# Seventeen more projection tiles of the last layer computed ahead, thirteen of them beside the end of the third attention

### What does this kernel compute?

```python
h = h + _L1_attn_ref(_layernorm(h), L1_attn_w_qkv, L1_attn_w_out, L1_attn_b_out, L1_attn_scale)
x = _layernorm(h)                                # 64 images x 36 tokens x 192
pooled = x.mean(axis=1)
ck = relu(pooled @ w1.T) @ w2.T                  # 64 x 3072 scores
probs = softmax(ck)
_, idx = top_k(probs, 768)
mask = zeros_like(probs).at[b, idx].set(1.0)     # 768 of 3072 hidden units for each image
hidden = relu(einsum('btd,fd->btf', x, w_mfc) * mask[:, None, :])
h = h + einsum('btf,ef->bte', hidden, w_proj)
```

### What does the change do?

The tiles of units 0 to 3 that are computed early go from 67 to 84 of 96. Thirteen of them are now computed in the last iterations of the third attention: TensorE at places of `UP_PLACES` (iteration counted from the end, place in it), ScalarE's relu into a slot at places of `KEEP_PLACES`. The other 71 stay in selection, where each round still has two, and seven instead of three stand ahead of the first round's sum. Two thirds of the first weights are split earlier: the first third by GpSimd alone, the second by ScalarE (high) and GpSimd (low), once the last projection of the attention is done. The weights are held as three sets of tiles of a third each, the first two where the attention's weights were, and the room of selection's buffers moves (its scores share the room of `w2`). The GpSimd loop of the attention has one iteration more.

```diff
+    for g in range(-2, self.n + 1):                  # gpsimd, attention
...
+            if g == self.n - 3:
+                after(pool, s["Q"], nth(self.n - 1, self.q_per, self.q_per - 1))
+                after(pool, self.tail.s["xl"], 2 * (g - self.third - 3))
+                self.tail.high_first(pool)
+                self.tail.low(pool, 0)
+                pool.wait_ge(self.tail.s["low"], 2)
+            if g == self.n - 2:
+                after(pool, self.tail.s["xl"], 2 * (g - self.third - 3))
+                self.tail.low(pool, 1)
+                pool.wait_ge(self.tail.s["low"], 4)
...
+        def keep_tile(g, place):                     # scalar, attention
+            if self.tail and (g - self.n, place) in self.tail.KEEP_PLACES:
+                after(act, s["ss"], nth(self.n - 1, 2, 1))
+                self.tail.early_keep(act, self.tail.KEEP_PLACES.index((g - self.n, place)))
...
+            keep_tile(g, 0)                          # after copy_p(g - 1, 1)
             if this:
                 exps(g, 0)
...
+            keep_tile(g, 1)                          # after exps(g, 1)
...
+            keep_tile(g, 2)                          # after copy_o(g - 1, 1)
             if this:
                 exps(g, 2)
...
+            if g == self.n - 2:
+                after(act, s["Q"], nth(self.n - 1, self.q_per, self.q_per - 1))
+                self.tail.high(act, 1)
+            keep_tile(g, 3)
...
+        def tile(g, place):                          # tensor, attention
+            if self.tail and (g - self.n, place) in self.tail.UP_PLACES:
+                after(pe, s["Qev"], nth(self.n - 1, self.q_per, self.q_per - 1))
+                self.tail.early_up(pe, self.tail.UP_PLACES.index((g - self.n, place)))
...
+            tile(g, 0)                               # after scores(g, 0), turn_p(g - 1, 1)
...
+            tile(g, 1)                               # after values(g - 1, 0)
...
+            tile(g, 2)                               # after values(g - 1, last)
...
+            tile(g, 3)                               # after output(g - 1)
         for n in range(self.n + 4, self.x_turns):
             turn_x(n)
+            tile(self.n + 1, n - self.n - 4)
...
+    UP_PLACES = [(-2, 1), (-2, 2), (-2, 3), (-1, 0), (-1, 1), (-1, 2), (-1, 3), (0, 0), (0, 1), (0, 2), (0, 3), (1, 0), (1, 1)]
+    KEEP_PLACES = [(-2, 2), (-2, 3), (-1, 0), (-1, 1), (-1, 2), (-1, 3), (0, 0), (0, 1), (0, 2), (0, 3), (1, 0), (1, 1), (1, 2)]
+    BESIDE = len(UP_PLACES)
...
-        self.spilled = [m for m, (u, g0, n, t) in enumerate(self.order) if u < self.EARLY_UNITS and (t % 3 or u and t == HT // 2)]
+        self.spilled = [m for m, (u, g0, n, t) in enumerate(self.order) if u < self.EARLY_UNITS and t % 8]
...
+    def early_bank(self, j):
+        return self.bank[j % 2 if j < self.BESIDE else 3 + (j - self.BESIDE) % 3]
+
+    def early_up(self, pe, j):
+        s = self.s
+        u, g0, n, t = self.order[self.early[j]]
+        pe.wait_ge(s["low"], 2 * (t // self.THIRD + 1))
+        if j < self.BESIDE:
+            pe.wait_ge(s["xl"], 2 * (g0 + n))
+            if j >= 2:
+                pe.wait_ge(s["relu"], j - 1)
+        elif j >= self.BESIDE + 3:
+            pe.wait_ge(s["relu"], j - 2)
+        self.project_up(pe, self.early_bank(j), g0, n, t).then_inc(s["early"], 1)
...
+    def high_first(self, pool):
+        pool.wait_ge(self.loaded["rawU"], 96)
+        for m in range(2):
+            pool.tensor_copy(self.wu[0][2 * m][:, :], self.raw[0][m][:, :]).then_inc(self.s["high"], 1)
...
+        at0 = self.BESIDE                            # tensor_select, after the first layer's matmuls
+        self.early_up(pe, at0)
         pe.wait_ge(s["c1s"], 1)
...
+        self.early_up(pe, at0 + 1)                   # after the scores' matmuls
         pe.wait_ge(s["max"], self.half // 512 + 1)
         across(0, sm[:, 6:7], start=True, stop=True).then_inc(s["across"], 1)
-        early(0)
+        self.early_up(pe, at0 + 2)
+        self.early_up(pe, at0 + 3)
         pe.wait_ge(s["pre"], 2)
         across(1, sm[:, 14:15], start=True, stop=True).then_inc(s["across"], 1)
-        early(1)
-        early(2)
+        self.early_up(pe, at0 + 4)
+        self.early_up(pe, at0 + 5)
+        self.early_up(pe, at0 + 6)
         pe.wait_ge(s["padding"], 2)
         for n in range(self.BITS):
...
-            early(2 * n + 3)
-            early(2 * n + 4)
+            self.early_up(pe, at0 + 2 * n + 7)
+            self.early_up(pe, at0 + 2 * n + 8)
...
-        high(0)                                      # scalar_select
-        high(1)
+        at0 = self.BESIDE
+        self.early_keep(act, at0)
         act.wait_ge(s["pre"], 1)
...
-        high(2)
-        for j, m in enumerate(self.early):
+        for j in range(at0 + 1, len(self.early)):
+            self.early_keep(act, j)
+            if j == at0 + 3:
+                self.high(act, 2)
```

More of the change, by code:

```diff
@@ L138, in build_in @@
     B = Attention("B", shared, weights=wB, wout={"B": oB}, bias=None, image_of=image_of, row_of=row_of, loaded=loaded, **common)
-    F = FeedForward(nc, sem, Plan(region), Plan(shared.end), Plan(small_at), oD_at, bank, h, ident, ones, loaded, wD_at)
+    F = FeedForward(nc, sem, Plan(region), Plan(shared.end), Plan(small_at), oD_at, bank, h, ident, ones, loaded,
+                    Plan(wD_at))
     CD = Attention("CD", shared, weights={"C": splitC, "D": splitD}, wout={"C": oC, "D": oD},
@@ L167, in _ @@
         F.load(sp, ins)
+        F.spill(sp, 0, F.BESIDE)
         phase_end(sp, "D")
         F.load_weights(sp, ins)
-        F.spill(sp)
+        F.spill(sp, F.BESIDE, F.stores)
+        F.spilled_all(sp)
         F.store(sp, out, stored)
@@ L1151, in gpsimd @@
         second(2)
-        for g in range(-2, self.n):
+        for g in range(-2, self.n + 1):
             if self.tail:
@@ L1163, in gpsimd @@
             tail_lo(g - self.third - 4)
-        for f in range(GROUPS - 4, GROUPS):
+            if g == self.n - 3:
[8 more added lines that the diff above has]
+                pool.wait_ge(self.tail.s["low"], 4)
+        for f in range(GROUPS - 3, GROUPS):
             tail_lo(f)
@@ L1430, in scalar @@
                 roots(g + 2, 0)
+            if g == self.n - 2:
+                after(act, s["Q"], nth(self.n - 1, self.q_per, self.q_per - 1))
+                self.tail.high(act, 1)
+            keep_tile(g, 3)
         if self.tail:
             tail_root(GROUPS - 2)
+            keep_tile(self.n + 1, 0)
             copy_x(self.n + 4)
             copy_x(self.n + 5)
+            keep_tile(self.n + 1, 1)
             tail_root(GROUPS - 1)
             copy_x(self.n + 6)
+            keep_tile(self.n + 1, 2)
     def tensor(self, pe, ahead=None):
@@ L1697, with __init__ @@
     OUT = 2 * DIM
-    def __init__(self, nc, sem, plan, late, small, small_end, bank, h, ident, ones, loaded, above):
+    UP_PLACES = [(-2, 1), (-2, 2), (-2, 3), (-1, 0), (-1, 1), (-1, 2), (-1, 3), (0, 0), (0, 1), (0, 2), (0, 3), (1, 0), (1, 1)]
+    KEEP_PLACES = [(-2, 2), (-2, 3), (-1, 0), (-1, 1), (-1, 2), (-1, 3), (0, 0), (0, 1), (0, 2), (0, 3), (1, 0), (1, 1), (1, 2)]
+    BESIDE = len(UP_PLACES)
+    def __init__(self, nc, sem, plan, late, small, small_end, bank, h, ident, ones, loaded, weights):
         self.h, self.ident, self.bank, self.loaded = h, ident, bank, loaded
         two = range(2)
-        late_at, first_raw_at = late.at, small.at
+        late_at, first_raw_at, above = late.at, small.at, weights.at
         self.xh = late("f_xh", [128, 2, self.NT], F32R)
@@ L1727, in __init__ @@
         self.w2 = over("f_w2", [12, HID])
+        self.raw_at = over.at
         self.raw = [raw_of(small, 0), raw_of(over, 1)]
@@ L1732, in __init__ @@
         slot = lambda p, n: p(f"f_slot{n}", [128, unit])
[L1733 to L1741, removed]
+        again = Plan_at(late, late.at)
@@ L1742, in __init__ @@
+        self.p = again("f_p", [128, self.half])
+        self.scan = again("f_scan", [128, self.half])
+        again.at = self.raw_at
+        self.maskT = again("f_maskT", [128, HT, self.NI])
+        self.eq = again("f_eq", [128, self.half], BF16)
+        assert again.at <= above
+        up = lambda p, k: [p(f"f_wu{k}{n}", [128, third], F32R) for n in range(4)]
+        self.wu = [up(weights, 0), up(weights, 1), up(plan, 2)]
+        self.wd = plan("f_wd", [128, HT, self.OUT], F32R)
         at = plan.at
-        assert small.at <= at - 4 * 4 * HID, (small.at, at)
@@ L1744, in __init__ @@
         self.raw_down = plan("f_raw_down", [128, HT, DIM])
-        self.raw.append(raw_of(plan, 2))
+        self.raw.append([plan("f_raw20", [128, third]), weights("f_raw21", [128, third])])
         again = Plan_at(plan, at)
-        self.hid = [again(f"f_hid{n}", [128, self.UNIT * GT]) for n in range(4)]
-        self.hid_hi = [again(f"f_hid_hi{n}", [128, self.UNIT * GT], F32R) for n in range(4)]
```

(87 more changed lines are left out.)

### What does the profiler show before the change?

How to read it: one execution, slowest core, us unless ns; L and a number is a source line. 1 busy time by engine, 2 the same in 40 slices (tenths; PEclk the granted TensorE clock), 3 DMA queues, 4 the chain that set the end, 5 groups by cost and what they waited for, 6 DMA issues and landing times.

```text
span 1238.4 us, 26655 instructions
## 1 busy us (share of the span) xinstructions
PE 1154.8 (93%) x8874; PEld 1004.7 (81%) x8874; DVE 928.0 (75%) x2392; ACT 862.9 (70%) x3158; POOL 452.6 (37%) x477
## 2 busy tenths in 40 slices
PE   6998779988899999999999999999977998999998
PEld 3996657766788888888888888888865777999998
DVE  5668998886799999999877778887764887455433
ACT  2666877977788888888888888888854544444332
POOL 0001121123233443344334444444415302888754
PEclk9999998999899999999999999999977999999999
DMA  9402002000000000000030000000004442344100
GB/s 372 156 1 78 1 1 78 2 1 2 1 2 2 2 2 2 2 2 2 2 81 1 2 2 2 1 2 1 2 1 139 180 179 79 106 120 133 57 12 16
DMA packets 25460, 56.50 MB, mean 46 GB/s; under 512 B 4079, under 2 KB 21983, under 8 KB 24031
## 3 DMA queue, kind: packets, MB, share of 16 engines
q1 hardware_dynamic: 25324, 54.80, 13.3%
HBM read 39.97 MB, written 14.82 MB: 44 GB/s over the span
## 4 chain that ended last, share of the span: by engine, by line
PE 64%; DVE 17%; ACT 14%; issue 4%; DMA 0%; POOL 0%; SPq 0%; DVEq 0%; POOLq 0%; ACTq 0%
ACT t_p L1269 7%; PE bank L1579 7%; PE bank L378 5%; DVE f_eq L1984 4%; PE bank L1553 4%; PE bank L1501 4%; PE bank L1544 3%; PE bank L1570 3%; PE bank L1521 3%; PE bank L1505 3%; PE bank L1502 3%; PE bank L1504 3%; PE bank L1503 3%; PE bank L1530 2%; PE bank L2093 2%
## 5 line engine op out<-in xcount | busy, mean ns | idle before, releaser
L1269 ACT ACTIVATE t_p<-bank,t_nmax 108x108 f32<-108x108 f32 x792 | 270.3, 367 | 38.2 <-DVE t_nmax L781 36.9
L1108 POOL TENSOR_TENSOR t_sq<-t_raw 108x768 f32<-108x768 f32 x88 | 153.8, 1747 | 137.4 <-ACT t_raw L1217 136.5
L2218 POOL TENSOR_TENSOR f_hid_lo<-f_hid,f_hid_hi 128x432 fp32r<-128x432 f32 (+2 forms) x144 | 143.3, 1015 | 106.9 <-ACT f_hid_hi L2204 106.5
L1269 ACT ACTIVATION_READ_ACCUMULATOR t_p<-bank,t_nmax 108x1 f32 x792 | 174.8, 221 | 0.0
L781 DVE TENSOR_REDUCE t_nmax<-bank 108x2 f32<-108x216 f32 (+1 forms) x242 | 121.8, 518 | 45.9 <-PE bank L1544 26.8
L2204 ACT CAST f_hid_hi<-f_hid 128x432 fp32r<-128x432 f32 (+2 forms) x144 | 72.5, 514 | 113.2 <-DVE f_hid L2175 93.5
L798 DVE TENSOR_TENSOR t_p<-t_p,t_rinv 108x432 f32<-108x432 f32 x198 | 145.9, 737 | 6.8
L1553 PE MATMUL bank<-ident,t_p 108*108 108x108 f32 x792 | 109.5, 261 | 23.6 <-ACT t_pT L1277 22.0
L1553 PEld LDWEIGHTS bank<-ident,t_p 108*108 108x108 f32 x792 | 81.8, 133 | 56.2 <-ACT t_pT L1277 35.8
L1277 ACT COPY t_pT<-bank 108x432 f32<-108x432 f32 x198 | 106.5, 539 | 25.3 <-PE bank L1553 25.3
L2175 DVE SCALAR_TENSOR_TENSOR f_hid<-bank,f_maskT 128x432 f32<-128x432 f32 (+2 forms) x77 | 39.6, 514 | 96.7 <-PE bank L2050 93.5
(11 more groups left out here) (228 smaller groups left out, 3304.8 us busy)
## 6 DMA issues: line engine op xcount, KB each, us to landing
spilled<-f_slot SPq DMA_DIRECT2D x59, 216.0 KB, 1.9
f_slot<-spilled SPq DMA_DIRECT2D x59, 216.0 KB, 2.5
A_x<-in_x SPq DMA_DIRECT2D x5, 1728.0 KB, 18.5
A_w<-in_tok_w SPq DMA_DIRECT2D x5, 768.0 KB, 7.2
f_raw_down<-in_w_proj SPq DMA_DIRECT2D x1, 2304.0 KB, 10.5
out_tokens<-h SPq DMA_DIRECT2D x21, 81.0 KB
f_raw<-in_w_mfc SPq DMA_DIRECT2D x3, 512.0 KB, 5.0
f_raw<-in_w_mfc SPq DMA_DIRECT2D x6, 256.0 KB, 6.0
```

The lines of the kernel that those rows point to most:

```text
L1108: pool.tensor_tensor(sq, v, v, ALU.mult).then_inc(s["sq"], 1)
L1269: act.activation(b.p[g % 2][:, m, :], self.scores_of(g, m), ACT.Exp, bias=b.nmax[:, m:m + 1], accum_out=b.rsum[:, m:m + 1]).then_inc(s["ex ...
L2218: pool.tensor_tensor(self.hid_lo[m % 4][:, c], self.hid[m % 4][:, c], self.hid_hi[m % 4][:, c].bitcast(F32), ALU.subtract).then_inc(s["lo" ...
```

### How long did it take before?

| | |
|---|---|
| time, median of 3 runs | 1236.3 us |
| the profiled execution's own time | 1240.33 us |
| its span in the profile | 1238.4 us, mean granted TensorE clock 0.976 |
| TensorE busy | 1154.8 us (93%) |
| VectorE busy | 928.0 us (75%) |
| ScalarE busy | 862.9 us (70%) |
| GpSimd busy | 452.6 us (37%) |

### What was expected?

TensorE was taken to bound the last layer's second half, with GpSimd close. Terms: -14 (second half) + 6 (tiles beside attention) - 3 (clock) + 1 (start of selection) = -10 us, 1226 us; 8 in 10 between 1215 and 1238.

### Did it help?

The kernel needs nearly the same time, 0.43% less.

The changed kernel takes 1232.81 us (median of 20 runs, 1230.49 to 1235.21), the one before 1238.11 us in the same comparison (20 runs, 1232.56 to 1240.96). The ratio is 0.9957 with a 95% interval of 0.9947 to 0.9967: 5.3 us or 0.43% faster. The profiled executions are 7.1 us apart (spans of 1238.4 and 1231.3 us); the one before ran 2.2 us above its median (1240.33 us), the one after 0.3 us above (1233.1 us).

What follows compares the result with a forecast made beforehand.

Steps and rivals of the forecast that it cites:

- 14 us from the second part: Last layer's second half: 16.2 us from 17 tiles taken away, less about 2 us that GpSimd gives back.
- 4 us against it ahead of selection's rounds: End of attention and start of selection: +6 us from tiles, -3 from the clock, +1 at the start.
- Taking 17 tiles out of a TensorE-bound stage gives 16 us.: Last layer's second half, units 0 to 3: 17 tiles of 0.95 us fewer on TensorE give back 16.2 us.
- GpSimd comes close to TensorE and gives 2 us of it back.: Same stage: subtractions at 1.08 us against TensorE's 1.07 us a tile, so about 2 us of the gain lost.
- Thirteen tiles beside the attention put 6 us on the path, and the clock gives back 3.: End of attention: half of 12.4 us of tiles comes onto the path; filled gaps keep the clock higher, 3 us back.
- The split of the weights beside the attention costs nothing.: End of attention: no term given for the earlier weight split; it was only counted as off the start of selection.
- The start of selection costs 1 us more, its score matmuls could run at full clock.: Start of selection: added tiles cost 1.8 us each at 0.50 clock, 12 matmuls could fall from 5.38 to 2.7; net +1 us.
- The slower side, 1246 us with all tiles at half clock,: Extra tiles at half clock put 16 us on the path, selection's start 5; GpSimd leaves 11 of the gain: 1246 us.

### Why was the prediction wrong in size?

The forecast was 1226 us, 10 us less than before; measured were 5.3 us less (1232.81 against 1238.11 us, ratio 0.9957, interval 0.9947 to 0.9967). Direction and the main mechanism were right. **The measured gain comes from the second part of the last layer: it fell from 200.5 to 187.7 us, 12.8 us, since 17 of its projection tiles are computed earlier. The end of the attention, 4.4 us longer, and the start of selection, 1.8 us longer, took half of that back; the rounds of selection gave 0.5 us.** That makes the 7.1 us between the two profiled executions. Between the medians it is 5.3 us; the profiled one before was 2.2 us above its median and the one after 0.3 us, and no run shows where in the kernel that difference lies. The profiles of the kernels compared here differ by up to 5 us even ahead of 901 us, where all of them do the same work.

The forecast had 14 us from the second part and 4 us against it ahead of selection's rounds. Two of its steps failed: the weight split beside the attention was put at nothing and cost 1.8 us, and what takes back part of the 16 us was sought in GpSimd, where it was a wait at each turn from one unit to the next, 3.0 us in all.

- *Taking 17 tiles out of a TensorE-bound stage gives 16 us.* Right: a tile is five matmuls 0.196 us apart, 0.98 us, so 16.6 us by the starts. (The 0.190 us of the forecast average in 20 short matmuls of 128x128.)
- *GpSimd comes close to TensorE and gives 2 us of it back.* The amount lost was 3.8 us, and the reason was wrong. With half of each subtraction's columns left out from the fifth tile on (87.1 us of subtractions instead of 143.1) the units behind the first stayed at 28.3 us, where the gain expected from their four tiles would have made it 27.3. What took it back is the turn from one unit to the next: TensorE has to wait until VectorE and ScalarE have emptied the two output banks, 0.70 us by the profile and 1.05 us from one matmul's start to the next instead of 0.20, three times. The kernel before had the same wait and didn't show it, since a projection tile happened to stand there. With the same number of tiles left in the stage, but one of them in that place, the second part fell from 187.7 to 184.7 us and the kernel to 1227.42 us (ratio 0.9916, 0.9893 to 0.9939). That is 5.4 us below the changed kernel, and only the 3.0 us are the turns'. The rest of what was lost, about 0.8 us, falls in the first unit, where TensorE starts 0.1 us late behind each subtraction; that it is GpSimd was not isolated, and profiles differ by 0.7 us there.
- *Thirteen tiles beside the attention put 6 us on the path, and the clock gives back 3.* Right within the scatter: without them, the weights still split there, the end of the attention is 2.6 us shorter, and two blocks of output matmuls take 4.05 and 4.17 us instead of 2.12 and 2.11. That is 4.0 us given back by the granted clock, at 0.50 before and at or near full speed after, and so 6.6 us laid on the path, worked out and not measured. In two more profiles of the same code in this stretch the first of the thirteen tiles ran at full clock, and the tiles cost 1.4 us net instead of 2.6.
- *The split of the weights beside the attention costs nothing.* This was never priced, and it is the step that failed in this stretch: with no tile there but the split kept, the end of the attention took 41.74 us instead of 39.94, 1.8 us more. Beside GpSimd's split two VectorE operations on the chain took 1.09 and 2.39 us instead of 0.61 and 0.95 us, in the kernel with the tiles and in the one without. VectorE's timeline before, then after, and GpSimd's first two subtractions after, with shortest, median and longest of its four in ns:

```profile
900.98 0.61 DVE L798 TENSOR_TENSOR t_p<-t_p,t_rinv 108x432 f32<-108x432 f32 x1
...
903.23 0.95 DVE L774 TENSOR_TENSOR t_raw<-t_raw,t_rn 108x768 f32<-108x768 f32 x1
```

```profile
900.99 1.09 DVE L801 TENSOR_TENSOR t_p<-t_p,t_rinv 108x432 f32<-108x432 f32 x1
...
903.72 2.39 DVE L777 TENSOR_TENSOR t_raw<-t_raw,t_rn 108x768 f32<-108x768 f32 x1
```

```profile
902.95 5.39 POOL L1932 TENSOR_TENSOR f_wu<-f_raw,f_wu 128x1024 fp32r<-128x1024 f32 x2
L1932 POOL TENSOR_TENSOR f_wu<-f_raw,f_wu x4: 2354/2416/3080, 902.9 to 918.4; 128x1024 fp32r<-128x1024 f32 x4
```

GpSimd's first subtraction took the shortest, 2.35 us, and ends at 905.30 us, and VectorE's operation, begun at 903.72, ends 0.8 us behind that, near the 0.95 us that it takes alone, as if it had stood still until then. The subtraction behind it, from 905.25 us on, took the longest, 3.08 us, 0.7 us more than the first. The shorter VectorE operation, 1.09 us, stood beside GpSimd's copies of the high part (from 900.58 us on). The Trainium skill, SBUF — State Buffer, section "Who interferes with whom", says that a VectorE instruction with two SBUF inputs contends with a GpSimd instruction that reads SBUF, that the port pair they share is an exclusive lock, and that the order of issue decides who blocks. The trace agrees: the operation that came second ended later by about what was left of the first, a one-input reduction beside the split kept its duration (0.92 us before and after), and only operations with two SBUF inputs grew.
- *The start of selection costs 1 us more, its score matmuls could run at full clock.* They didn't: 5.38 us before and after. The tiles beside the attention held the clock at 1.00 up to 945 us, but TensorE was busy only 1.57 of the last 5.3 us, and over the 7.7 us behind that the granted clock was 0.54. The Trainium skill, TensorE: Matmul & The Clock Gate, section "What's actually happening", gives 1.2 GHz as the state of an idle TensorE and 2.4 GHz as that of a busy one; by that rule, too, filled gaps further ahead don't keep the clock up behind a new one, and the trace agrees. The two tiles put ahead of the scores and the maxima cost 1.27 and 0.91 us in TensorE's order, of which what follows gave 0.4 us back. With both moved away the start took 13.03 instead of 14.60 us, against 12.79 before; the kernel's time, 1230.82 us, doesn't tell it from the changed one (intervals 0.9912 to 0.9955 and 0.9947 to 0.9967). In three more profiles with the unchanged start it took 15.2 to 15.6 us.
- *The slower side, 1246 us with all tiles at half clock,* did not come: the clock stayed up once the tiles ran. Only the first of them, at 908.4 us, had its matmuls 0.36 us apart.

### What carries over to other kernels?

When tiles are taken out of a stage that an engine bounds, look at what the tiles that stay hide: a wait once per unit (here the emptying of the output banks) shows as soon as none of them stands there, and where they stand then counts beside how many there are (3.0 us here for the same three tiles a unit, as much as three tiles more would have taken). A neighbour at 92% busy is a suspect and no cause: with half of the columns taken off GpSimd's subtractions the kernel's time stayed the same (1233.04 against 1232.81 us). And price what prepares the moved work: a GpSimd pass over SBUF beside a chain of two-input VectorE operations cost 1.8 us.

### What did the runs show of the hardware?

- A VectorE operation of 108x768 with two SBUF inputs took 2.39 us instead of 0.95 beside a GpSimd subtraction, in the changed kernel and in each of its four edited versions (2.39 to 2.40 us); a one-input reduction over the same columns of the same size stayed at 0.92 us.
- TensorE's clock behind a pause differed from run to run of nearly the same code: the first matmuls of the second part came 0.196 us apart in the changed kernel's profile (full clock) and 0.36 us apart in that with half the subtractions and in that with the tile at the turn (half clock). The end of the attention took 43.1 to 44.3 us in four profiles with the same code there, and the start of selection 14.6 to 15.6 us in four. Differences of 1 us in one profile's stretch are within this.
- Five float32r matmuls of 128x128 by 128x432 started 0.98 us apart at full clock and 1.80 us at half clock.
